# A three-stage decoder block on 8 cores: fp32 turns issued as transposes, a new order of all engines in the last stage, and one scaling moved to GpSimd

## The chip, the cores and the metric

One Trainium2 chip, eight cores, the same program on each over its own share of the batch; the cores do not talk to each other. The time is that of the slowest core, in device microseconds (us). The engines are PE (TensorE, with its weight loads PEld), DVE (VectorE), ACT (ScalarE), POOL (GpSimd) and SP (DMA issue). Each works through its own list of instructions in order and waits on semaphores.

## The reference

`x` is (128, 128, 256) fp32, `ctx` likewise. Three blocks follow one another, each with a residual and a layer norm:

```python
x = layernorm(x + self_attention(x))        # 16 heads of 16, with bias table; Wq Wk Wv Wo
x = layernorm(x + cross_attention(x, ctx))  # q from x; k, v from ctx; 16 heads of 16; Wout
gate, y = fp4_linear(x, w_gate), fp4_linear(x, w_up)   # 256 -> 704
x = layernorm(x + fp4_linear(silu(gate) * y, w_down))  # 704 -> 256

def fp4_quant_dequant(x):                   # blocks of 16 along the last dim
    scale = max(max(abs(xb)) / 6, 1e-12)
    q = GRID[searchsorted(MID, abs(xb / scale))] * sign(xb) * scale
```

The products are wanted in fp32 accuracy, and the rounding to the fp4 grid needs it.

## The kernel before

**Tiles and stages.** A core has 16 tiles of 128 tokens by 256. Stage 1 (some 150 us) does self attention of all tiles and fills the rounded FFN weights. Its output goes through DRAM because the reference folds heads and batch. Stage 2 does all the rest, and everything below is about stage 2.

**Split matmuls.** A value in fp32 is split into two fp16 parts, high and low, and a product is the sum of three fp16 products (`PARTS`). To split a turned (transposed) activation, PE turns it in fp32 into PSUM, ACT copies it out as the fp16 high part, PE takes the high part off in PSUM (`take_off`, a matmul with a negative identity), and ACT copies the rest as the low part.

**Two ways to turn.** `turn` issues `pe.transpose` (used for att, ct, ctx, the maxima). `turn_whole` issues `pe.matmul` with the identity as moving operand; it is used for x1, xq and h, where an accumulation must follow in the same bank.

**Rounds.** Stage 2 is a software pipeline written out by hand: `for r in range(TILES + 7)` on PE and DVE and POOL, `TILES + 8` on ACT. In round r PE works for tile r (output projection of self attention), r-2 and r-1 (x1, queries), r-3 (scores, softmax, attention), r-4 (cross output projection), r-5 (gate and up), r-6 and r-7 (h, down projection). The order of the calls in each engine's loop body is the order of its list. Keys and values of memory tiles 8 to 15 (`more_keys_values`, "kv" below) are made in the first rounds of stage 2.

**PE's tiled work.** In cross attention a head group lies in 32 rows of the array: `first_scores` (8 matmuls a pair), `tile_products` (24 a pair), `shift_scores` (2 a pair, 512 columns) use a 32-row part of the array each, `attend_tile` a 32-column part; all else uses the whole array. The scores of tile r-3 are two pairs of banks, pair 0 and pair 1.

**DVE's chains.** `Rounding` is the fp4 rounding: maxima, nudge, reciprocal, divide, exponents, constants, add, take off, then a last product by the block scales: `dequantise_x` writes xq, and for h `dve.tensor_tensor(blocks(hq...), blocks(tg), spread(hs))` (L1428) writes hq, for which PE's `turn_hq` waits. The norms take bn_stats and bn_aggr on DVE, `rsqrt_var` on POOL (add eps into var, power into rstd), and then ACT (x1, output) or DVE (`normalise_x2`).

**PSUM.** Eight banks: 0 to 3 are `scores`, 4 to 7 are `work`. Every result has a fixed bank, shared with others in time; a producer waits on the semaphore of the last reader.

Of the kernel before, what the change touches and what calls it, by code (L numbers as in the profile page):

```python
# [41 lines left out]
MEM_TILES = {"last maxima": range(0, 1), "exponentials": range(1, 2), "context": range(2, 3), "attention": range(3, 8)}  # L42
PIECES = 12
# [7 lines left out]
for _name, _width in (("ident", P), ("parity", 2), ("gates", 4), ("bq_bk", 2 * D), ("bv", D), ("bias", 2 * P),  # L51
# [16 lines left out]
    "xq_c xt_ps_c xq_high xt_rest_c xq_low gate0 up0 gate1 up1 tanh0 tanh1 gated0 gated1 h0 h1 hq "  # L68
# [63 lines left out]
def build(nc, xt, x, ctxt, w_self, w_cross, w_ffn, small, out):  # L132
# [3 lines left out]
    with es:  # L136
# [119 lines left out]
        def at_bank(n):  # L256

            return scores[:, n, :] if n < GROUPS else bank[n - GROUPS]

# [69 lines left out]
        def _(engine):  # L329
# [175 lines left out]
            def bank_group(g):  # L505

                return at_bank(2 + g) if g < 2 else at_bank(4 + g)

            def more_keys_values(t, to, freed, count):

                pe.wait_ge(s["mem_split"], t + 1)
                pe.wait_ge(s[freed], count)
# [18 lines left out]
            def turn_attention(t):  # L531
                if tile(t):
                    pe.wait_ge(s["att_in" + str(t % 2)], 16 * (t // 2 + 1))
                    if t == 4:
                        pe.wait_ge(s["k_low"], 14)
                    elif t == 5:
                        pe.wait_ge(s["sum_n"], 1)
                    else:
                        at_least(pe, "h0", t - 5)
                    turn(at_bank(5), att[:, t % 2, :], KC).then_inc(s["cn_ps_o"], 1)  # L540

            def project_attention(t):
                if tile(t):
                    if t == 0:
                        pe.wait_ge(s["k_low"], 7)
                    elif t == 3:
                        pe.wait_ge(s["k_low"], 12)
                    elif t < 5:
                        pe.wait_ge(s["sum_o"], t)
                    else:  # L550
                        pe.wait_ge(s["gated0"], t - 4)
                    pe.wait_ge(s["cn_o"], t + 1)
                    by_token_biased(at_bank(4), no.cn, wself[:, 3, :, :], out_bias[:, 0, :]).then_inc(s["wo_o"], 1)

            def turn_x1(t):
                if tile(t):
                    at_least(pe, "h1", t - 3)
                    pe.wait_ge(s["x1"], t + 1)
                    turn_whole(at_bank(3), x1[:, t % 4, :], KC).then_inc(s["xt_ps_b"], 1)

            def rest_of_x1(t):
                if tile(t):
                    pe.wait_ge(s["x1_high"], t + 1)
                    take_off(at_bank(3), neg_ident[:, 0, :], flat(xt16_b[:, 0, :, :]), D).then_inc(s["xt_rest_b"], 1)

            def project_queries(t):
                if tile(t):
                    at_least(pe, "gated1", t - 2)
                    pe.wait_ge(s["x1_low"], t + 1)
                    heads_project(at_bank(0), wcross16, xt16_b, 0, KC, False, True).then_inc(s["q_ps_b"], 1)  # L570

            def rest_of_queries(t):
                if tile(t):
                    pe.wait_ge(s["q_b"], t + 1)
                    for m in range(2):
                        ins = pe.matmul(at_bank(0)[:, 0:KC * P], neg_ident[:, 1, :], flat(a.q[:, t % 2, 0, m, :, :]),
# [3 lines left out]
            def first_scores(t, pair):  # L580
                if tile(t):
                    pe.wait_ge(s["k_low"], 10 if t < 10 else TILES)
                    if pair:
                        at_least(pe, "h_low", t - 3)
                    else:
                        at_least(pe, "h1", t - 2)
                        pe.wait_ge(s["x1_low"], min(t + 2, TILES))
# [8 lines left out]
            def turn_tile_maxima(t):  # L596
                if tile(t):
                    pe.wait_ge(s["q_low_b"], t + 1)
                    pe.wait_ge(s["max_b0"], t + 1)
                    turn_maxima(at_bank(0)).then_inc(s["mt_ps_b"], 1)  # L600

            def tile_products(t, pair):
                if tile(t):
                    pe.wait_ge(s["q_low_b"], t + 1)
                    pe.wait_ge(s["max_b" + str(pair)], t + 1)
# [16 lines left out]
            def attend_tile(t, pair):  # L622
                if tile(t):
                    pe.wait_ge(s["exp_b" + str(pair)], t + 1)
                    ins = attend(at_bank(2), pair, t % 2)
# [3 lines left out]
            def turn_attended(t):  # L629
                if tile(t):  # L630
                    pe.wait_ge(s["ct_b"], t + 1)
                    turn(at_bank(2), a.ct, 4).then_inc(s["tok_b"], 1)

            def turn_context(t):
                if tile(t):
                    at_least(pe, "cn_o", min(t + 5, TILES))
                    pe.wait_ge(s["ctxn_b"], t + 1)
                    turn(at_bank(5), flat(a.ctx[:, t % 2]), KC).then_inc(s["cn_ps_n"], 1)

            def project_context(t):  # L640
                if tile(t):
                    pe.wait_ge(s["cn_n"], t + 1)
                    by_token_biased(at_bank(5), nb.cn, wcross[:, 3, :, :], out_bias[:, 1, :]).then_inc(s["wo_n"], 1)

            def turn_xq(t):
                if tile(t):
                    pe.wait_ge(s["xq_c"], t + 1)
                    turn_whole(at_bank(4), xq, KC).then_inc(s["xt_ps_c"], 1)

            def rest_of_xq(t):  # L650
                if tile(t):
                    pe.wait_ge(s["xq_high"], t + 1)
                    take_off(at_bank(4), neg_ident[:, 0, :], flat(xqt16[:, 0, :, :]), D).then_inc(s["xt_rest_c"], 1)

            def gate_or_up(t, half, kind):

                at = kind * I + half * HALF
                by_token_split(at_bank(((4, 5), (0, 3))[half][kind]), xqt16, lambda part, c: wgu[:, part, c, at:at + HALF], HALF)\
# [7 lines left out]
            def up(t, half):  # L666
                if tile(t):
                    if half:
                        pe.wait_ge(s["exp_b0"], min(t + 3, TILES))
                    else:  # L670
                        pe.wait_ge(s["sum_n"], min(t + 2, TILES))
                    gate_or_up(t, half, 1)

            def turn_hq(t):
                if tile(t):
                    pe.wait_ge(s["hq"], t + 1)
                    turn_whole(work[:, 2:4, :].rearrange("p b n -> p (b n)"), hq, IC).then_inc(s["ht_ps"], 1)

            def rest_of_hq(t):
                if tile(t):  # L680
                    pe.wait_ge(s["h_high"], t + 1)
                    take_off(work[:, 2:4, :].rearrange("p b n -> p (b n)"), neg_ident[:, 2, :], hqt16[:, 0, :], IP)\
                        .then_inc(s["ht_rest"], 1)

            def down(t, parts):
                if tile(t):
                    for n in parts:
                        h_part, w_part = PARTS[n]
                        if n == 0:
                            at_least(pe, "sum_f", t)  # L690
                            if t == 0:
                                pe.wait_ge(s["k_low"], TILES)
                        pe.wait_ge(s[("h_high", "h_low")[h_part]], t + 1)
                        for c in range(IC):
                            ins = pe.matmul(at_bank(1)[:, 0:D], hqt16[:, h_part, c * P:(c + 1) * P], wdn[:, w_part, c, :],
# [4 lines left out]
            for r in range(TILES + 7):  # L700
                turn_attention(r)
                if r == 3:
                    more_keys_values(11, at_bank(4), "sum_o", 3)
                rest_of_hq(r - 7)
                if r == 6:
                    more_keys_values(15, at_bank(1), "k_low", 15)
                if r == 2:
                    more_keys_values(10, at_bank(1), "k_low", 8)
                down(r - 7, (0, 1))
                first_scores(r - 3, 1)  # L710
                rest_of_x1(r - 2)
                turn_xq(r - 5)
                if r == 1:
                    more_keys_values(9, at_bank(2), "k_low", 8)
                turn_context(r - 4)
                rest_of_queries(r - 3)
                first_scores(r - 3, 0)
                down(r - 7, (2,))
                rest_of_xq(r - 5)
                project_context(r - 4)  # L720
                if r == 3:
                    more_keys_values(12, at_bank(1), "k_low", 11)
                gate(r - 5, 0)
                turn_tile_maxima(r - 3)
                tile_products(r - 3, 1)
                up(r - 5, 0)
                tile_products(r - 3, 0)
                shift_scores(r - 3, 0)
                if r == 3:
                    more_keys_values(13, at_bank(5), "cn_o", 4)  # L730
                gate(r - 5, 1)
                shift_scores(r - 3, 1)
                project_attention(r)
                up(r - 5, 1)
                if r == 4:
                    more_keys_values(14, at_bank(1), "k_low", 13)
# [772 lines left out]
```

## Time and profile before

| what | us |
|---|---|
| median of 3 runs (457.08 to 457.30) | 457.23 |
| the profiled execution, its own time | 457.41 |
| its span on the slowest core (core 5) | 455.3 |
| spans of the eight cores | 449.9 to 455.3 |
| stage 2 begins (first turn of att) | 155.6 |

The execution's time is 2.1 us more than the span of its slowest core. In the page, "busy" of PE is from the start of the first to the modelled end of the last of overlapping matmuls, so what a group of matmuls takes of PE's time is read as the distance from its start to the start of the next group in the timeline, not as its duration.

### The profile page before, as it was taken

To read this page: it belongs to the slowest core of one execution; us is meant where nothing else is said; L and a number is where in the kernel's file an instruction comes from. 1 tells how busy PE (TensorE), PEld (TensorE's weight loads), DVE (VectorE), ACT (ScalarE), POOL (GpSimd) and SP (SyncE) were. 2 spreads that over 40 slices of the span, in tenths; PEclk is the share of its full clock that TensorE was granted. 3 is DMA by queue.
4 is the path that set the end of the run, shared out by engine and by line. 5 is a ranking of instruction groups with operands and counts; after the bars stand their busy time and mean duration, and the time that the engine had idled before them with its cause. 6 is when DMAs were issued, how large, how long until landed. Compare 5 with 4: busy or idle time off the path is not lost.

```text
span 455.3 us, 13954 instructions; the slowest of 8 cores (449.9 to 455.3 us)
## 1 busy us (share of the span) xinstructions
PE 419.2 (92%) x5908; PEld 315.1 (69%) x5908; DVE 364.9 (80%) x855; ACT 288.7 (63%) x563; POOL 102.3 (22%) x197
## 2 busy tenths in 40 slices
PE   1699999999999899999999999999999999999664
PEld 1466767676667787877787787787787687777452
DVE  3689999999854345779889888989989989998980
ACT  2278888889897578755655655655655665564322
POOL 1124242322111341222122222123123121212110
PEclk9999999999999999999999999999999999999985
DMA  7941212121282220000000010010000000000000
GB/s 168 336 174 15 24 14 26 14 26 14 25 199 26 48 71 24 26 24 14 13 24 26 13 36 25 13 37 24 14 24 13 14 13 4 13 13 14 12 12 23
DMA packets 42302, 18.78 MB, mean 41 GB/s; under 512 B 34048, under 2 KB 40192, under 8 KB 42112
## 3 DMA queue, kind: packets, MB, share of 16 engines
q1 hardware_dynamic: 42240, 17.90, 16.3%
q8 instruction: 46, 0.75, 0.7%
q14 instruction: 16, 0.13, 0.1%
HBM read 13.70 MB, written 4.19 MB: 39 GB/s over the span
## 4 chain that ended last, share of the span: by engine, by line
PE 62%; DVE 25%; ACT 5%; DMA 4%; issue 3%; POOL 0%; SPq 0%; DVEq 0%; POOLq 0%; ACTq 0%
PE work L96 30%; PE scores L96 29%; DVE mx L120 7%; DVE q L117 3%; PE scores L99 2%; DMA xt_a<-xt 2%; DVE wnorm L114 2%; ACT scores L102 2%; DMA wraw<-ctxt 2%; PE work L99 2%; DVE wmagic L111 1%; DVE ctx L114 1%; DVE tg L114 1%; DVE v L117 1%; DVE wblock L120 1%
## 5 line engine op out<-in xcount | busy, mean ns | idle before, releaser
L102 ACT ACTIVATE e<-scores 128x1024 f32<-128x1024 f32 x48 | 47.8, 1043 | 23.8 <-PE scores L96 23.8
L120 DVE TENSOR_REDUCE mx<-scores 128x8 bf16<-128x1024 f32 x48 | 57.3, 1225 | 3.3 <-PE scores L96 3.2
L102 ACT ACTIVATE hqt<-work 128x768 f16<-128x768 f32 x32 | 26.0, 811 | 32.0 <-PE work L96 32.0
L102 ACT ACTIVATE scores<-bias_kq 128x1024 f32<-128x1024 f32 x32 | 32.8, 1024 | 16.5 <-DVE mx L120 16.4
L96 PE MATMUL scores<-wdn,hqt 128*128 128x256 f16 x288 | 38.4, 282 | 0.0
L96 PE MATMUL work<-wgu,xqt 128*128 128x352 f16 x192 | 33.7, 313 | 0.5 <-ACT xqt L102 0.5
L114 POOL TENSOR_TENSOR var_n<-mv_n,eps 128x1 f32<-128x1 f32 x16 | 11.6, 724 | 99.4 <-DVE mv_n L129 99.4
L96 PE MATMUL scores<-wgu,xqt 128*128 128x352 f16 x192 | 33.7, 313 | 0.0
L96 PEld LDWEIGHTS scores<-wdn,hqt 128*128 128x128 f16 x288 | 28.2, 101 | 6.9 <-issue 0.3
L96 PE MATMUL work<-xt_a,wself 128*128 128x128 f16 x384 | 31.2, 231 | 0.0
L96 PE MATMUL work<-small_sb,hq 128*128 128x128 f32 x192 | 26.9, 292 | 3.9 <-DVE hq L114 3.9
L96 PEld LDWEIGHTS work<-small_sb,hq 128*128 128x128 f32 x192 | 23.9, 200 | 7.2 <-DVE hq L114 4.5
L114 DVE TENSOR_TENSOR tg<-tg,hm 128x704 f32<-128x704 f32 x32 | 28.4, 887 | 0.1
L102 ACT ACTIVATE q<-scores,qk_scale 128x256 f16<-128x256 f32 x64 | 26.7, 473 | 0.4
L96 PEld LDWEIGHTS work<-xt_a,wself 128*128 128x128 f16 x384 | 26.5, 104 | 0.0
L96 PEld LDWEIGHTS scores<-wgu,xqt 128*128 128x128 f16 x192 | 17.4, 98 | 13.0 <-issue 3.7
L114 POOL TENSOR_TENSOR wnorm<-wnorm,wmagic 128x384 f32<-128x384 f32 x12 | 11.0, 915 | 65.9 <-DVE wnorm L114 65.9
L102 ACT ACTIVATE ct<-scores 128x512 f32<-128x512 f32 x16 | 9.6, 598 | 25.4 <-PE scores L96 25.4
L120 DVE TENSOR_REDUCE mx<-work 128x8 bf16<-128x1024 f32 x16 | 19.7, 1230 | 7.4 <-PE work L96 7.4
L96 PEld LDWEIGHTS work<-wgu,xqt 128*128 128x128 f16 x192 | 17.5, 98 | 11.1 <-ACT xqt L102 0.7
L96 PE MATMUL scores<-bias_qk,ident 128*128 128x512 f16 x64 | 20.1, 397 | 3.5 <-ACT e L102 2.2
L114 POOL TENSOR_TENSOR var_o<-mv_o,eps 128x1 f32<-128x1 f32 x16 | 4.2, 260 | 84.4 <-DVE mv_o L129 84.4
(182 smaller groups left out, 1107.7 us busy)
## 6 DMA issues: line engine op xcount, KB each, us to landing
wraw<-w_ffn SPq DMA_DIRECT2D x3, 768.0 KB, 12.1
xt_a<-xt SPq DMA_DIRECT2D x4, 512.0 KB, 13.9
x_o<-x SPq DMA_DIRECT2D x16, 128.0 KB, 2.0
ctx_dram<-ctx SPq DMA_DIRECT2D x16, 128.0 KB, 3.2
wraw<-ctxt SPq DMA_DIRECT2D x4, 512.0 KB, 8.6
att<-ctx_dram SPq DMA_DIRECT2D x16, 128.0 KB, 2.0
out<-y_sb SPq DMA_DIRECT2D x16, 128.0 KB, 1.7
wself<-w_self SPq DMA_DIRECT2D x2, 512.0 KB, 9.3
```

What stands on the lines that cost most here:

```text
L96: return self.carry(self.engine.matmul(*a, **k))
L99: return self.carry(self.engine.transpose(*a, **k))
L102: return self.carry(self.engine.activation(*a, **k))
L111: return self.carry(self.engine.tensor_scalar(*a, **k))
L114: return self.carry(self.engine.tensor_tensor(*a, **k))
L117: return self.carry(self.engine.scalar_tensor_tensor(*a, **k))
L120: return self.carry(self.engine.tensor_reduce(*a, **k))
```

## The change

It touches stage 2 alone. (1) `turn_whole` passes `is_transpose=True`. (2) Each engine's loop body is written in another order, with other banks (table `BANK`) and the waits that these banks need. (3) The product that writes hq is taken from DVE and is `scale_h` on POOL, at the end of POOL's round; DVE's `h_take_off` signals it by a new semaphore `rounded`. (4) Some steps are one round later: `turn_x1`, `turn_hq`, `turn_attended` and the second up projection.

```diff
+BANK = {"att": 4, "h": 6, "tok": 0, "pair0": 4, "pair1": 2, "x1": 7, "cn": 6, "won": 6, "woo": 6, "xq": 0, "mt": 7,
+        "gate0": 7, "up0": 4, "gate1": 0, "up1": 3, "q": 1, "down": 1, "ct": 7, "kv8": 2, "kv9": 0, "kv10": 3,
+        "kv11": 0, "kv12": 1, "kv13": 0, "kv14": 1, "kv15": 5}
...
             def turn_whole(to, src, n):
                 for c in range(n):
-                    ins = pe.matmul(to[:, c * P:(c + 1) * P], src[:, c * P:(c + 1) * P], ident, start=(c % 4 == 0), stop=True,
-                                    skip_group_check=True)
+                    ins = pe.matmul(to[:, c * P:(c + 1) * P], src[:, c * P:(c + 1) * P], ident, is_transpose=True,
+                                    start=(c % 4 == 0), stop=True, skip_group_check=True)
...
             def turn_tile_maxima(t):
                 if tile(t):
-                    pe.wait_ge(s["q_low_b"], t + 1)
+                    pe.wait_ge(s["x1_low"], min(t + 2, TILES))
                     pe.wait_ge(s["max_b0"], t + 1)
+                    pe.wait_ge(s["max_b1"], t + 1)
...
             def turn_hq(t):
                 if tile(t):
+                    pe.wait_ge(s["sum_o"], min(t + 7, TILES))
+                    pe.wait_ge(s["ct_b"], min(t + 4, TILES))
+                    if t >= TILES - 3:
+                        pe.wait_ge(s["gated0"], min(t + 2, TILES))
                     pe.wait_ge(s["hq"], t + 1)
...
+            def scale_h(t):
+                if tile(t):
+                    pool.wait_ge(s["rounded"], t + 1)
+                    at_least(pool, "ht_ps", t)
+                    pool.tensor_tensor(blocks(hq[:, 0:I]), blocks(tg[:, :]), spread(hs[:, t % 2, :]), ALU.mult)\
+                        .then_inc(s["hq"], 1)
+
             for r in range(TILES + 7):
                 first_norm(r)
...
+                second_norm(r - 3)
+                if r == 4:
+                    low_of_mem(15)
+                scale_h(r - 5)
...
+            def h_take_off(t):
+                if tile(t):
+                    ready(round_h.done)
+                    dve.tensor_tensor(tg[:, :], tg[:, :], hm[:, :], ALU.subtract).then_inc(s["rounded"], 1)
...
-                    dve.tensor_tensor(blocks(hq[:, 0:I]), blocks(tg[:, :]), spread(hs[:, hd % 2, :]), ALU.mult)\
-                       .then_inc(s["hq"], 1)
```

The new order, at the places that matter. **PE, a round of the middle, before**, from the gate projection on. `wgu,xqt` are gate and up projections, `ident_bf,mx` is the turn of the maxima, `q,xt_a` the score products (keys lie in xt_a), `mt,minus` the shifts, `wself,cn_o` the projection of self attention, `e,v` attention, `small_sb,hq` the turn of h (an fp32 instruction counts once here):

```order
L96 MATMUL work<-wgu,xqt 128x352 x6
L99 MATMUL scores<-ident_bf,mx 128x128 x4
L96 MATMUL work<-q,xt_a 128x128 x24
L96 MATMUL work<-wgu,xqt 128x352 x6
L96 MATMUL scores<-q,xt_a 128x128 x24
L96 MATMUL scores<-mt,minus 128x512 x2
L96 MATMUL scores<-wgu,xqt 128x352 x6
L96 MATMUL work<-mt,minus 128x512 x2
L96 MATMUL work<-out_bias,ones 128x256
L96 MATMUL work<-wself,cn_o 128x256 x2
L96 MATMUL scores<-wgu,xqt 128x352 x6
L96 MATMUL scores<-e,v 32x128 x16
```

**The same stretch of the change:**

```order
L102 MATMUL work<-ident_bf,mx 128x128 x4
L99 MATMUL scores<-q,xt_a 128x128 x24
L99 MATMUL work<-q,xt_a 128x128 x24
L99 MATMUL work<-mt,minus 128x512 x2
L99 MATMUL scores<-mt,minus 128x512 x2
L99 MATMUL work<-wgu,xqt 128x352 x6
L99 MATMUL work<-out_bias,ones 128x256
L99 MATMUL work<-wself,cn_o 128x256 x2
L99 MATMUL work<-wgu,xqt 128x352 x6
L99 MATMUL scores<-xt_b,wcross 128x128 x12
L99 MATMUL scores<-wgu,xqt 128x352 x6
L99 MATMUL work<-e,v 32x128 x16
```

Products and shifts now stand together, and the three FFN projections behind them. **PE, the head of the round in the change**, with what each row waits for; `q,neg_ident` belongs to the queries' low part, `ct` is attention's result, `xt_a,q` the first scores, `hqt,neg_ident` the take-off of h, `wdn,hqt` the down projection:

```order
L99 MATMUL scores<-q,neg_ident 128x256 [waits q_b]
L99 MATMUL work<-small_sb,hq 128x128 [waits sum_o,ct_b,hq]
L102 MATMUL scores<-small_sb,ct 128x128 [waits gated1]
L99 MATMUL work<-xt_a,q 128x128 [waits cn_o]
L99 MATMUL work<-xt_a,q 128x128 x7
L99 MATMUL scores<-xt_a,q 128x128 [waits h1]
L99 MATMUL scores<-xt_a,q 128x128 x7
L99 MATMUL work<-hqt,neg_ident 128x512 [waits h_high]
L99 MATMUL work<-hqt,neg_ident 128x256
L99 MATMUL scores<-wdn,hqt 128x256 x12
L99 MATMUL work<-small_sb,x 128x128 [waits h_low,x1]
```

The two first scores, before on either side of the turns of xq and ctx, now follow each other, and the turn of h stands only two short groups ahead of its own take-off's wait. **DVE before**, from the sums of the norm of x2 (`mv_n`) on:

```order
L129 BN_AGGR mv_n<-st_n 128x2 [waits dve_step]
L114 TENSOR_TENSOR tg<-tg,hm 128x704 [waits dve_step]
L117 SCALAR_TENSOR_TENSOR r_f<-scores,x 128x256 [waits y,down_c]
L114 TENSOR_TENSOR tg<-tg,hm 128x704 [waits dve_step]
L117 SCALAR_TENSOR_TENSOR hh<-th,work 128x352 [waits tanh0]
L114 TENSOR_TENSOR hq<-tg,hs 128x704 [waits dve_step,ht_ps]
L111 TENSOR_SCALAR x<-r_n,mv_n,rstd_n 128x256 [waits rstd_n]
L114 TENSOR_TENSOR hh<-hh,work 128x352 [waits gated0,up0]
```

**DVE in the change, from the same instruction:**

```order
L132 BN_AGGR mv_n<-st_n 128x2 [waits dve_step]
L120 SCALAR_TENSOR_TENSOR r_f<-scores,x 128x256 [waits y,down_c]
L117 TENSOR_TENSOR tg<-tg,hm 128x704 [waits dve_step]
L114 TENSOR_SCALAR x<-r_n,mv_n,rstd_n 128x256 [waits rstd_n]
L123 TENSOR_REDUCE xs_c<-x 128x16 [waits dve_step]
L120 SCALAR_TENSOR_TENSOR hh<-th,work 128x352 [waits tanh0]
```

Between the sums and the step that needs POOL's rstd_n there stood five instructions, and now there are two. **POOL's round in the change:**

```order
L117 TENSOR_TENSOR var_n<-mv_n,eps 128x1 [waits stat_n]
L117 TENSOR_TENSOR rstd_n<-var_n,neg_half 128x1 [waits pool_step]
L117 TENSOR_TENSOR hq<-tg,hs 128x704 [waits rounded,ht_ps]
L117 TENSOR_TENSOR var_o<-mv_o,eps 128x1 [waits x1,stat_o]
L117 TENSOR_TENSOR rstd_o<-var_o,neg_half 128x1 [waits pool_step]
```

The product for hq is new there, behind the norm of x2 and ahead of the next round's first norm.

## Rows read from the trace of the kernel before

**Rows 1.** Windows: stretch, length, busy us by engine, granted clock, DMA.
```profile
155.60:217.00 61.40, 59.75 (x816) 46.94 (x814) 41.85 (x103) 41.45 (x98) 16.11 (x34) 1.00 0.11 32
...
250.60:351.50 100.90, 100.90 (x1216) 76.50 (x1215) 88.52 (x216) 61.74 (x127) 22.52 (x50) 1.00 0.08 22
...
368.30:413.30 45.00, 45.00 (x565) 33.32 (x562) 41.78 (x98) 26.96 (x54) 8.40 (x17) 1.00 0.03 10
...
424.20:435.30 11.10, 8.39 (x62) 6.13 (x61) 10.91 (x27) 3.81 (x7) 1.83 (x5) 1.00 0.04 13
...
441.60:455.30 13.70, 7.59 (x32) 5.50 (x32) 1.52 (x5) 2.71 (x4) 2.00 (x6) 0.50 0.05 19
```

**Rows 2.** Timeline of PE, one round: start, us, engine, line, instruction.
```profile
247.57 1.60 PE L96 MATMUL work<-small_sb,hq 128*128 128x128 f32 x12
249.01 0.83 PE L96 MATMUL scores<-xt_b,wcross 128*128 128x128 f16 x12
249.68 0.66 PE L96 MATMUL scores<-small_sb,x 128*128 128x128 f32 x4
250.18 0.60 PE L99 MATMUL scores<-small_sb,ct 128*128 128x128 f32 x4
250.62 0.38 PE L99 MATMUL work<-small_sb,att 128*128 128x128 f32 x2
...
253.02 0.61 PE L96 MATMUL work<-small_sb,xq 128*128 128x128 f32 x4
253.47 0.38 PE L99 MATMUL work<-small_sb,ctx 128*128 128x128 f32 x2
...
256.07 1.06 PE L96 MATMUL work<-wgu,xqt 128*128 128x352 f16 x6
256.97 0.39 PE L99 MATMUL scores<-ident_bf,mx 128*128 128x128 bf16 x4
257.29 0.84 PE L96 MATMUL work<-q,xt_a 32*128 32x128 f16 x24
258.06 1.07 PE L96 MATMUL work<-wgu,xqt 128*128 128x352 f16 x6
259.06 0.84 PE L96 MATMUL scores<-q,xt_a 32*128 32x128 f16 x24
259.74 0.38 PE L96 MATMUL scores<-mt,minus 32*128 32x512 bf16 x2
```

**Rows 3.** Tiles ct and xq: records of each form over 16 tiles.
```profile
L99 PE MATMUL scores<-small_sb,ct x64: 272/273/278, 177.5 to 413.1; 128*128 128x128 f32 x64
L96 PE MATMUL work<-small_sb,xq x64: 275/275/377, 188.8 to 428.7; 128*128 128x128 f32 x64
```

**Rows 4.** Groups by form: DVE's scaling and maxima, a scaling on POOL.
```profile
L114 DVE TENSOR_TENSOR hq<-tg,hs 128x704 f32<-128x704 f32 x16 | 14.2, 885 | 0.1
L120 DVE TENSOR_REDUCE mx<-scores 128x8 bf16<-128x1024 f32 x48 | 57.3, 1225 | 3.3 <-PE scores L96 3.2
L114 POOL TENSOR_TENSOR wnorm<-wnorm,wblock 128x384 f32<-128x384 f32 x12 | 10.1, 839 | 0.9
```

**Rows 5.** POOL's norm of x2: ns min/median/max over all tiles.
```profile
L114 POOL TENSOR_TENSOR var_n<-mv_n,eps x16: 190/800/802, 182.2 to 419.4; 128x1 f32<-128x1 f32 x16
L114 POOL TENSOR_TENSOR rstd_n<-var_n,neg_half x16: 548/548/1208, 182.5 to 420.3; 128x1 f32<-128x1 f32 x16
```

**Rows 6.** Timeline of DVE around that norm in one round.
```profile
307.69 0.17 DVE L129 BATCH_NORM_AGGREGATE mv_n<-st_n 128x2 f32<-128x6 f32 x1
307.81 0.89 DVE L114 TENSOR_TENSOR tg<-tg,hm 128x704 f32<-128x704 f32 x1
```

**Rows 7.** Timeline of ACT and PE late in stage 2.
```profile
424.25 0.81 ACT L102 ACTIVATE hqt<-work 128x768 f16<-128x768 f32 x1 [2.97 <-PE work L96]
...
425.12 0.50 PE L96 MATMUL work<-hqt,neg_ident 128*128 128x512 f16 x2 [0.90 <-ACT hqt L102]
...
441.62 2.93 PE L96 MATMUL work<-small_sb,hq 128*128 128x128 f32 x12 [2.97 <-DVE hq L114]
```

More of the change, by code:

```diff
@@ L254, in tile, with at_bank, at_banks @@
             return 0 <= t < TILES
-        def at_bank(n):
+        def at_bank(name):
+            n = BANK[name]
             return scores[:, n, :] if n < GROUPS else bank[n - GROUPS]
+        def at_banks(name):
+            first, src = BANK[name] % GROUPS, (scores, work)[BANK[name] // GROUPS]
+            return src[:, first:first + 2, :].rearrange("p b n -> p (b n)")
         def fill_target(part, f):
@@ L1252, in _, with stats, __init__ @@
+                def stats(self, t, side=0):
+                    if tile(t):
+                        ready(self.halves)
+                        dve.bn_aggr(self.t.mv[:, side, :], self.t.st[:, :]).then_inc(s["stat_" + self.name], 1)
             class Rounding:
-                def __init__(self, tiny, norm, magic):
+                def __init__(self, tiny, norm, magic, nudged, inverse, src):
                     self.tiny, self.norm, self.magic = tiny, norm, magic
-                def maxima(self, src, nudged):
-                    self.nudged = nudged
-                    self.done = mark(dve.tensor_reduce(nudged, blocks(src), AX_X, ALU.max, apply_absolute_value=True))
@@ new lines, in maxima, with nudge @@
+                def maxima(self, t):
+                    if tile(t):
+                        self.done = mark(dve.tensor_reduce(self.nudged(t), blocks(self.src(t)), AX_X, ALU.max,
+                                                           apply_absolute_value=True))
+                def nudge(self, t):
+                    if tile(t):
+                        ready(self.done)
+                        self.done = mark(dve.tensor_scalar(self.nudged(t), self.nudged(t), NUDGE / 6.0, self.tiny,
+                                                           ALU.mult, ALU.max))
@@ new lines, in reciprocal, with divide @@
+                def reciprocal(self, t):
+                    if tile(t):
+                        ready(self.done)
+                        self.done = mark(dve.reciprocal(self.inverse, self.nudged(t)))
+                def divide(self, t):
+                    if tile(t):
+                        ready(self.done)
+                        self.done = mark(dve.tensor_tensor(blocks(self.norm), blocks(self.src(t)), spread(self.inverse),
+                                                           ALU.mult))
@@ L1288, in _, with add, take_off @@
+                def add(self, t):
+                    if tile(t):
+                        ready(self.done)
+                        self.done = mark(dve.tensor_tensor(self.norm, self.norm, self.magic, ALU.add))
+                def take_off(self, t):
+                    if tile(t):
+                        ready(self.done)
+                        self.done = mark(dve.tensor_tensor(self.norm, self.norm, self.magic, ALU.subtract))
             norm_o, norm_n, norm_f = Norm("o", no), Norm("n", nb), Norm("f", nf)
-            round_x = Rounding(NUDGE * TINY, xn_c[:, :], xm_c[:, :])
@@ L1335, in normalise_x2, with x_maxima @@
                                                           nb.rstd[:, 0:1], ALU.subtract, ALU.mult))
+            def x_maxima(t):
+                if tile(t):
+                    ready(round_x.done)
+                    round_x.maxima(t)
             def dequantise_x(t):
@@ L1341, in dequantise_x, with h_maxima @@
                        .then_inc(s["xq_c"], 1)
+            def h_maxima(t):
+                if tile(t):
+                    dve.wait_ge(s["h0"], t + 1)
+                    dve.wait_ge(s["h1"], t + 1)
+                    round_h.maxima(t)
             def times_gate(t, half):
@@ L1354, in times_up, with h_divide @@
                     h = hh[:, t % 2, half * HALF:(half + 1) * HALF]
-                    dve.tensor_tensor(h, h, at_bank((5, 3)[half])[:, 0:HALF], ALU.mult).then_inc(s["h" + str(half)], 1)
+                    dve.tensor_tensor(h, h, at_bank("up" + str(half))[:, 0:HALF], ALU.mult).then_inc(s["h" + str(half)], 1)
+            def h_divide(t):
+                if tile(t):
+                    if t >= TILES - 2:
+                        dve.wait_ge(s["hq"], t)
+                    round_h.divide(t)
```

443 lines of the change are left out of this document (199 added, 244 removed).

## The prediction

> **What bounds the kernel now.** I read the windows of stage 2 first. From 250.60 to 351.50 lie six rounds in 100.9 us, 16.8 us each, and PE is busy in all of it at clock 1.00, while DVE has 88.52 us, 14.75 a round, and ACT and POOL far less [rows 1]. The same holds to 413.3. So about twelve rounds are PE's own list, and DVE stands 2 us a round behind it. In the first 61.4 us of the stage PE lacks 1.65 us. After 413 the roles change: from 424.20 to 435.30 DVE is busy in 10.91 of 11.10 us and PE in 8.39. The last 13.7 us run at granted clock 0.50, the lower level of 1.2 GHz; they follow 2.97 us in which PE waited for hq [rows 1, 7].
>
> Then I read PE's timeline of one round for what each group costs: the distance from its start to the next start. The turn of h is 12 records in 1.44 us (247.57 to 249.01), x1 4 in 0.50, xq 4 in 0.45, but ct, issued as a transpose, 4 in 0.44 and these 4 are four blocks, where the 4 of xq are two [rows 2]. Over 16 tiles ct has 64 records for 4 blocks a tile, xq 64 for 2 [rows 3]: an fp32 matmul passes twice, a transpose once, both at about 0.11 us a record. The same timeline gives the second cost. Six matmuls of 352 columns take 0.90 us when a whole-array group follows (256.07 to 256.97) and 1.00 when tiled products follow (258.06 to 259.06). Twenty-four products take 0.77 when a whole-array group follows (257.29 to 258.06), 0.68 when tiled shifts follow (259.06 to 259.74) [rows 2]. So going into tiled work and out of it costs about 0.1 us each way.
>
> **The turns.** Per tile h goes from 1.44 to 6 x 0.11 = 0.66, x1 from 0.50 to 0.22, xq from 0.45 to 0.22: 0.78 + 0.28 + 0.23 = 1.29 us. Bounds: 0, if the flag changed nothing (the ct records speak against it), and 1.35.
>
> **The grouping.** In the lists, a round of before has five separate stretches of row-tiled work (two first scores, products of pair 1, products and shifts of pair 0, shifts of pair 1); in the change there are two. Three fewer, at 2 x 0.107: 0.64 us. Bounds 0 and 0.7.
>
> **One round.** 16.79 - 1.29 - 0.64 = 14.86 us of PE work. I laid the change's list of PE out from 0 to 14.86 with these durations and checked each wait against the lists of the others. The closest is the take-off of h. The turn of h ends at 2.0; ACT first copies the queries' low part, then the high part of h for 0.81, until 3.0 to 3.1, and PE follows 0.06 later (424.25 + 0.81 to 425.12 [rows 7]); PE is there at 3.07. I take 0.06, bounds 0 and 0.4. The next: the turn of the maxima now waits for both maxima and stands at 7.2. DVE can pass its up product only after PE's second up projection, now at 0.22 to 1.12 of the next round; from there to the second maxima are two reductions of 1.23 [rows 4] and seven shorter instructions, at most 5 us, so it is done at 6.1: 1.1 us to spare. The banks' other waits have 0.5 us and more. So a round is 14.93, and rounds 8 to 15 gain 8 x 1.86 = **14.9 us**.
>
> **The scaling.** DVE loses 16 x 0.885, some 0.80 a round since starts overlap, and would be at 13.9. On POOL a like product takes 839 ns for 384 columns [rows 4]; for 704 that is 1.54 in proportion and 1.4 with a fixed part of 0.19 (the unblocked 128x1 sum [rows 5]); I take 1.45. It is hidden in a round: hq is wanted by PE more than 3 us later. What the new order adds on DVE is a wait. Behind the sums of the norm now come only r_f and the take-off, 1.14 us in all, ahead of x2, which needs rstd_n. POOL's var_n takes 800 ns in the middle though 190 are possible, and in those rounds DVE's 0.89 us subtraction of two operands in SBUF starts just before it (307.81) [rows 5, 6]. In the change it is the power that falls under this subtraction. It ends some 0.4 after it, so x2 comes at 1.85 in place of 1.26: 0.6 us of wait. DVE's round is then 14.5 at most, still under PE's 14.93: priced at nothing, covered by 0.4 us; if the cover is gone, each tenth costs about 1.3 us over the run.
>
> The Trainium skill (SBUF — State Buffer, Who interferes with whom) says that GpSimd and a DVE instruction with two SBUF inputs exclude each other for the whole instruction. The trace agrees in the 800 against 190 ns. By that rule scale_h, 1.45 us long, could hold DVE up by as much a round; but in the change DVE's next four us after rounded hold no such instruction until the divide of x. By the rule with a collision in every round the sum would be about 12 us worse, and that is a rival below.
>
> **The first rounds (0 to 7, 78.2 us).** Work taken out or put a round later, by the durations above: x1 eight turns at 0.50 to six at 0.22, 2.7; xq three, 0.7; h two at 1.44 to one at 0.66, 2.2; one turn of ct and one up projection later, 1.4; five tiles of grouping, 3.2: 10.2. Against it new idle time: in rounds 3 to 5 little lies between the scores and the turn of the maxima (two reductions, 2.4 us), and between shifts and attention, where ACT takes two exponentials, only two projections; I count 3.2 us, an estimate, bounds 1 and 5. Net **7.0 us**.
>
> **Rounds 16 to 18 (45.0 us).** The same list less the parts of finished tiles: 13.7 + 13.7 + 12.7 = 40.1, which gives 4.9. This includes paying for what came later. **4.9 us.**
>
> **The drain (413.3 to the end, 42.0 us).** Rounds 19 to 21 are DVE's. Each saves the 0.8 of the scaling, 2.4; each of the last chains gets POOL's 1.45 plus hand-over in place of 0.885, which counts once at the end, 0.7; the rstd wait, 0.6; the turns and up projections that moved a round later are now on the path between tiles, 2.1; and the last turn of h, at the low clock, shrinks from 2.93 to 1.5 [rows 7], 1.4. Net **0.4 us**, bounds -2.5 and +3.
>
> **Sum.** 14.9 + 7.0 + 4.9 + 0.4 = 27.2. The profiled execution took 457.4, 0.2 above the median of 457.23, so 457.3 - 27.2 gives about **430**; I say 430.5, since the small waits can only add.
>
> **Rivals.**
> A, as above, 427 to 434.
> B, the grouping pays nothing, or a new wait of 0.6 a round shows (take-off of h, maxima, x1 behind h_low): 16 x 0.64 = 10 us back, 437 to 441. For it: the round has one place with no slack. Against: both pairs of equal groups show the tenth.
> C, the clock. In rounds 20 and 21 the turn of h stands between two waits of PE. Before, 2.97 us of waiting went ahead of the fall to 0.50; if the rest of rounds 20 and 21 ran at that level, some 5 us of PE work would take twice as long, partly under DVE: 3 to 5 us, 434 to 436. For it: more waiting around fewer matmuls. Against: rounds 19 and 20 of before with waits of 0.9 kept 1.00. The Trainium skill (TensorE: Matmul & The Clock Gate, Part 4: PE-mode transpose) says that transposes do not count as PE being busy in the usual way, which would make this fall likelier; the middle with its turns of ct, att and ctx at clock 1.00 does not show it.
> D, DVE becomes the bound: scale_h holds it up by 1.45 in most rounds, or ACT's tanh comes late: 14.5 + 1.3 = 15.8 a round, 0.9 x 11 = 10 to 20 us back, 440 to 450.
> E, the flag does not halve the passes: 16 x 1.29 = 20.6 back, 451.
> F, slower. PE's turn of the maxima waits for DVE, which waits for PE's up projection: a loop. Every us by which DVE's stretch between them grows beyond the 1.1 spare goes on the round. From 1.1 + 1.93 = 3.0 us it is worse than 16.79; with 3.5 (scale_h ahead of POOL's norms in its queue, and these ahead of x2), 0.5 x 11 = 5 us, 462. Against: POOL has 3.75 us of work in 16.8.
>
> **How the numbers follow.** A 62%, B 14%, C 8%, D 7%, E 3%, F 5%, no difference 1%. The likeliest gives 430.5. 427 to 439 holds A, C and the lower half of B, less the tails of A; I leave 2 in 10 outside. A measurement of this kernel tells 0.2% (0.9 us) from no change. Faster is A to E, 0.94; F gives 0.05; within 0.2% 0.01.
>
> **What would show it.** Records of the turn of h 96 in place of 192, of x1 and xq 32 each in place of 64, six of h in 0.66 us. Rounds of 14.9 us with PE without idle time, or short waits for hqt alone. The six up or gate matmuls followed by attention alone at 1.00. DVE at 13.9 busy with 0.6 us ahead of x for rstd_n. POOL's hq near 1.45 us. In rounds 3 to 5 waits of PE for mx and e. The last turn at half clock in 1.5. The prediction is wrong if DVE's idle time vanishes in the middle, if PE waits for DVE at mx, or if PE's clock is under 1.00 before the last round.

## The result and the profile after

The changed kernel takes 441.46 us (median of 4 runs, 440.95 to 442.59) against 457.15 for the kernel before on the same chip (456.57 to 457.30). The ratio is 0.966, with an interval of 0.964 to 0.968: faster by 15.7 us. The forecast was 430.5 with a range of 427 to 439. The sign is right; the size is off by 11 us, and the time lies 2.5 us outside the range. Runs in which one die was held at a lower clock are left out of every median.

The page of the profile after, its span and its first and fourth parts:

```profile
span 439.6 us, 13652 instructions; the slowest of 8 cores (435.5 to 439.6 us)
PE 389.2 (89%) x5748; PEld 293.0 (67%) x5748; DVE 365.8 (83%) x839; ACT 288.5 (66%) x563; POOL 119.9 (27%) x213
DVE 62%; PE 15%; issue 8%; ACT 7%; POOL 6%; DMA 2%; SPq 0%; DVEq 0%; POOLq 0%; ACTq 0%
```

PE has less to do than before (389.2 us against 419.2). DVE has not, although its 16 products of 0.885 us [rows 4] are gone: 365.8 against 364.9. The chain that ended last, which was 62% PE and 25% DVE, is now 62% DVE. The windows by stretch (start:end, length, busy us of each engine, granted clock, share of DMA, GB/s); the second is rounds 8 to 15, the third 16 to 18, the rest the drain:

```profile
154.70:226.60 71.90, 67.50 (x967) 52.36 (x966) 53.44 (x125) 50.16 (x117) 19.03 (x38) 1.00 0.10 29
226.60:348.90 122.30, 117.64 (x1541) 91.57 (x1537) 118.21 (x279) 81.92 (x168) 38.60 (x72) 1.00 0.08 25
348.90:394.00 45.10, 39.88 (x544) 30.06 (x540) 43.43 (x100) 27.35 (x53) 12.50 (x21) 1.00 0.03 10
394.00:404.50 10.50, 9.56 (x67) 6.87 (x60) 8.32 (x23) 4.21 (x8) 1.45 (x5) 0.86 0.04 13
404.50:418.70 14.20, 9.54 (x66) 6.09 (x64) 13.45 (x31) 4.26 (x8) 4.91 (x7) 1.00 0.03 10
418.70:427.50 8.80, 5.00 (x26) 3.38 (x26) 6.58 (x13) 2.11 (x3) 2.39 (x6) 0.81 0.05 16
427.50:439.60 12.10, 6.06 (x26) 3.86 (x26) 1.03 (x3) 2.71 (x4) 1.93 (x6) 0.65 0.06 22
```

These answer to [rows 1]. In rounds 8 to 15 DVE is busy in 118.21 of 122.30 us and PE lacks 4.7. Before, PE was busy in all of a middle round. Where DVE's time went is told by two groups, and by the tile x over all 16 tiles (ns: min, median, max):

```profile
L114 DVE TENSOR_SCALAR x<-r_n,mv_n,rstd_n 128x256 f32<-128x256 f32 x16 | 21.4, 1340 | 7.7 <-POOL rstd_n L117 7.7
L117 POOL TENSOR_TENSOR hq<-tg,hs 128x704 f32<-128x704 f32 x16 | 22.1, 1382 | 12.9 <-DVE tg L117 12.9
L114 DVE TENSOR_SCALAR x<-r_n,mv_n,rstd_n x16: 414/1468/1523, 181.9 to 405.6; 128x256 f32<-128x256 f32 x16
```

The normalisation x2 took 407 ns in the median before (404 to 750); it takes 1468 now. DVE, POOL and PE in one round show what stands beside it (start us, us, engine, instruction, idle time before it and what ended it):

```profile
298.09 0.88 DVE L117 TENSOR_TENSOR tg<-tg,hm 128x704 f32<-128x704 f32 x1
299.41 1.47 DVE L114 TENSOR_SCALAR x<-r_n,mv_n,rstd_n 128x256 f32<-128x256 f32 x1 [0.44 <-POOL rstd_n L117]
300.91 0.42 DVE L123 TENSOR_REDUCE xs_c<-x 128x16 f32<-128x256 f32 x1
301.25 0.51 DVE L120 SCALAR_TENSOR_TENSOR hh<-th,work 128x352 f32<-128x352 f32 x1
```

```profile
297.95 0.19 POOL L117 TENSOR_TENSOR var_n<-mv_n,eps 128x1 f32<-128x1 f32 x1 [5.79 <-DVE mv_n L132]
298.21 1.16 POOL L117 TENSOR_TENSOR rstd_n<-var_n,neg_half 128x1 f32<-128x1 f32 x1
299.35 1.38 POOL L117 TENSOR_TENSOR hq<-tg,hs 128x704 f32<-128x704 f32 x1
```

```profile
300.17 1.06 PE L99 MATMUL scores<-wgu,xqt 128*128 128x352 f16 x6
301.81 1.08 PE L99 MATMUL work<-e,v 128*32 128x128 f32 x32 [0.59 <-DVE hh L120]
```

Read it from POOL. The power that gives rstd_n ends at 299.37. Two things waited for it: POOL's own product hq, next in its list, and DVE's x2. Both start then, at most 0.07 us apart, in each of the 14 rounds that hold both (tiles 0 and 1 are normalised before the first hq, and their x2 takes 0.41), because the end of one instruction releases both. x2 ends 0.15 us after hq does. Behind x2 in DVE's list stands the gate product (hh at 301.25), and the attention of PE, which needs its bank, waits 0.59 us for that.

The stretches, in us, as forecast and as measured in the versions that follow (e1 and so on are the experiments below):

| | to first attention's turn | rounds 0 to 7 | 8 to 15 (one) | 16 to 18 | drain to the span's end |
|---|---|---|---|---|---|
| before | 155.6 | 78.2 | 134.4 (16.8) | 45.0 | 42.0 |
| forecast | | 71.2 | 119.4 (14.93) | 40.1 | 41.6 |
| after | 154.7 | 71.9 | 122.3 (15.3) | 45.1 | 45.6 |
| e1, scale on DVE | 155.6 | 71.8 | 117.4 (14.7) | 43.3 | 42.7 |
| e2, x2 later | 155.9 | 71.8 | 116.7 (14.6) | 41.3 | 44.5 |
| e5, half the scale | 155.0 | 71.3 | 116.9 (14.6) | 43.3 | 42.0 |

With before's 155.6 the forecast's span is 427.9. The difference of 11.7 to 439.6 is -0.9 ahead of stage 2, 0.7 in the first rounds, 2.9 in rounds 8 to 15, 5.0 in 16 to 18 and 4.0 in the drain. The border between the last two stretches is only a place in PE's list: from round 16 to the span's end it is 81.7 as forecast, 90.7 after, 86.0 in e1 and 85.8 in e2.

### The profile page after: what moved, and what is told of

It is laid out like the page before. It is cut to its first block, busy times and chain, and to the rows that moved or that the text cites. A ratio compares the mean times of both kernels' runs of the same rounds, so it can differ in the third digit from the quotient of the medians.

```text
span 439.6 us, 13652 instructions; the slowest of 8 cores (435.5 to 439.6 us)
## 1 busy us (share of the span) xinstructions
PE 389.2 (89%) x5748; PEld 293.0 (67%) x5748; DVE 365.8 (83%) x839; ACT 288.5 (66%) x563; POOL 119.9 (27%) x213
## 4 chain that ended last, share of the span: by engine, by line
DVE 62%; PE 15%; issue 8%; ACT 7%; POOL 6%; DMA 2%; SPq 0%; DVEq 0%; POOLq 0%; ACTq 0%
DVE mx L123 14%; PE work L99 8%; PE scores L99 7%; DVE x L114 5%; POOL rstd_n L117 4%; DVE tg L117 3%; DVE q L120 3%; DVE ctx L117 3%; DVE hh L120 3%; DVE hm L114 3%; DVE hs L123 3%; DVE xn_c L117 2%; ACT scores L105 2%; DMA xt_a<-xt 2%; DVE wnorm L117 2%
## 5 line engine op out<-in xcount | busy, mean ns | idle before, releaser
L99 PE MATMUL work<-e,v 128*32 128x128 f32 x1024 | 35.3, 277 | 10.1 <-DVE hh L120 9.7
L99 PE MATMUL scores<-wdn,hqt 128*128 128x256 f16 x288 | 39.9, 290 | 0.0
L105 ACT ACTIVATE q<-scores,qk_scale 128x256 f16<-128x256 f32 x64 | 26.8, 471 | 16.9 <-PE scores L99 16.8
L99 PEld LDWEIGHTS work<-e,v 128*32 128x32 f32 x1024 | 26.0, 110 | 17.4 <-DVE hh L120 14.0
L99 PEld LDWEIGHTS scores<-wdn,hqt 128*128 128x128 f16 x288 | 30.0, 104 | 6.7 <-issue 0.3
L105 ACT ACTIVATE ct<-work 128x512 f32<-128x512 f32 x32 | 18.8, 589 | 19.1 <-PE work L99 18.9
L117 POOL TENSOR_TENSOR var_n<-mv_n,eps 128x1 f32<-128x1 f32 x16 | 3.6, 228 | 96.7 <-DVE mv_n L132 96.7
L114 DVE TENSOR_SCALAR x<-r_n,mv_n,rstd_n 128x256 f32<-128x256 f32 x16 | 21.4, 1340 | 7.7 <-POOL rstd_n L117 7.7
L99 PEld LDWEIGHTS work<-wgu,xqt 128*128 128x128 f16 x192 | 17.2, 98 | 14.9 <-issue 3.7
L117 POOL TENSOR_TENSOR hq<-tg,hs 128x704 f32<-128x704 f32 x16 | 22.1, 1382 | 12.9 <-DVE tg L117 12.9
## 6 DMA issues: line engine op xcount, KB each, us to landing
wraw<-w_ffn SPq DMA_DIRECT2D x3, 768.0 KB, 15.3
xt_a<-xt SPq DMA_DIRECT2D x4, 512.0 KB, 14.7
```

The lines of the kernel that those rows point to most:

```text
L99: return self.carry(self.engine.matmul(*a, **k))
L105: return self.carry(self.engine.activation(*a, **k))
L114: return self.carry(self.engine.tensor_scalar(*a, **k))
L117: return self.carry(self.engine.tensor_tensor(*a, **k))
```

## The experiments

**Theory:** POOL's hq holds x2 up, and DVE, with it, becomes the bound. **Rival:** PE's new list itself is longer than 14.9, or the new order's loops through DVE cost the time, wherever the scaling is done.

**e1, the scaling back on DVE.** In the changed kernel:

```
 POOL:                low_of_mem(15)
-                scale_h(r - 5)
 DVE:                 h_take_off(r - 5)
+                scale_h_dve(r - 5)
```

> The change, but with the product that writes hq back on DVE, right behind h's take-off; POOL has only its norms. Theory (collision): DVE's x2 takes 1.47 us in the change in place of 0.41 because POOL's hq product (1.38 us) starts just ahead of it and holds it up. Then here x2 is back at 0.41, its wait of 0.44 for rstd_n is covered by the 0.8 of the product, DVE's round is 15.34 - 1.06 - 0.44 + 0.80 = 14.6, PE bounds the rounds at 14.9, and the time is 433 to 435. Rival (order): the round of 15.34 comes from DVE's new order and its waits, whoever scales h; then DVE's round grows by 0.8 less 0.4 of covered wait to 15.7 and the time is 446 to 450.

Measured: 432.23 us (431.76 to 432.90), ratio 0.947 (0.945 to 0.948). DVE has 0.88 us more a tile to do, and the kernel is 9.2 us faster than with the scaling on POOL. The tile x over all tiles:

```profile
L114 DVE TENSOR_SCALAR x<-r_n,mv_n,rstd_n x16: 406/409/415, 182.9 to 398.6; 128x256 f32<-128x256 f32 x16
```

No x2 is held up. Of the 8.8 us between the spans 4.9 lie in rounds 8 to 15, 1.8 in 16 to 18 and 2.9 in the drain, and 0.9 goes the other way ahead of stage 2. The rival falls: with the same order of PE the round is 14.7. The time is 0.8 us below the range of the theory. In rounds 8 to 15 PE is busy in all but 1.2 us:

```profile
227.40:344.80 117.40, 116.22 (x1541) 90.97 (x1538) 115.66 (x285) 82.01 (x168) 27.79 (x64) 1.00 0.08 26
```

**e2, POOL keeps the scaling, x2 stands behind the up product.** Now hq lies beside DVE instructions of one SBUF tensor and one PSUM tensor:

```
+                times_gate(r - 4, 0)
+                norm_f.half_stats(r - 6)
+                times_up(r - 4, 0)
                 normalise_x2(r - 3)
-                times_gate(r - 4, 0)      (and below it: half_stats, times_up)
```

> The change, with DVE's x2 and its block maxima put behind the gate product, the sums of the last norm and the up product of half 0; hq stays on POOL. Theory (collision): the three steps that read PSUM or only one operand run under POOL's product, x2 starts 1.2 us later and is held up by 0.5 us at most, the wait for rstd_n is gone: DVE's round 15.34 - 0.44 - 0.6 to 1.0 = about 14.1, PE bounds at 14.9; 433 to 436. Rival (order; the x2 instruction is slow of itself in this program): x2 stays at 1.47, only the 0.44 is gained, 14.9 to 15.0 a round as well but x2 still 1.47: told apart by the duration of x2, and 437 to 439.

Measured: 431.48 us (430.49 to 431.65), ratio 0.944 (0.942 to 0.946). DVE and POOL in one round:

```profile
282.56 0.51 DVE L120 SCALAR_TENSOR_TENSOR hh<-th,work 128x352 f32<-128x352 f32 x1
283.00 0.42 DVE L129 BATCH_NORM_STATS2 st_f<-r_f 128x6 f32<-128x256 f32 x1
283.38 0.52 DVE L117 TENSOR_TENSOR hh<-hh,work 128x352 f32<-128x352 f32 x1
283.82 0.74 DVE L114 TENSOR_SCALAR x<-r_n,mv_n,rstd_n 128x256 f32<-128x256 f32 x1
```

```profile
283.03 1.38 POOL L117 TENSOR_TENSOR hq<-tg,hs 128x704 f32<-128x704 f32 x1
```

The up product, which starts and ends within hq, takes 0.52 us as ever. The gate product ends as hq begins and is no test; one in the last rounds of the changed kernel (418.37) starts within an hq (417.32 to 418.71) and takes 0.49. Sums of a norm, with one input in SBUF, start within that hq too (417.52) and take 0.42 as elsewhere. x2, which in the round shown starts within hq, again ends 0.15 us after it (284.56 against 284.41). So the hold-up belongs to what DVE runs, not to POOL being busy, and what was lost can be had back without taking the work off POOL. The gain was larger than that theory expected, by 1.5 us against the lower end. PE has no idle time in rounds 8 to 15, and DVE is nearly as busy (115.20):

```profile
227.65:344.30 116.65, 116.63 (x1541) 91.75 (x1538) 115.20 (x280) 81.92 (x168) 38.60 (x72) 1.00 0.09 26
```

**e5, the product over half of h** (the other half is set to zero once; that half of the computation is left out):

```
-  pool.tensor_tensor(blocks(hq[:, 0:I]), blocks(tg[:, :]), spread(hs[:, t % 2, :]), ALU.mult)
+  pool.tensor_tensor(blocks(hq[:, 0:HALF]), blocks(tg[:, 0:HALF]), spread(hs[:, t % 2, 0:HALF // BLK]), ALU.mult)
```

> The change, with POOL's product over 352 of the 704 columns of h only; the other half of hq is left at zero, so that half of h is missing from the result. Theory (collision): POOL's product takes 0.79 us, x2 0.41 + 0.47 = 0.88, the round 15.34 - 0.59 = 14.9 at PE's bound; 435 to 437. Rival (no collision): x2 stays at 1.47, 441.

Measured: 430.17 us (430.03 to 430.27), ratio 0.942 (0.941 to 0.943). POOL's product and DVE's x:

```profile
L117 POOL TENSOR_TENSOR hq<-tg,hs x16: 779/782/788, 207.5 to 415.5; 128x352 f32<-128x352 f32 x16
L114 DVE TENSOR_SCALAR x<-r_n,mv_n,rstd_n x16: 415/867/921, 182.3 to 396.5; 128x256 f32<-128x256 f32 x16
```

This is the dose: without hq x2 takes 0.41 us, with 0.78 us of hq 0.87, with 1.38 us of hq 1.47. The length follows POOL's in full. The time does not follow in proportion: half the dose costs nothing in rounds 8 to 15 (116.9 against 117.4 without), since there PE's list hides it. My expectation of 435 to 437 had laid the cost out evenly, and missed.

**e4, the changed kernel without the transposes' flag.**

```
-  ins = pe.matmul(to[...], src[...], ident, is_transpose=True, start=(c % 4 == 0), ...)
+  ins = pe.matmul(to[...], src[...], ident, start=(c % 4 == 0), ...)
```

> The change without the transpose flag on x1, xq and h. If turns and grouping are worth what was priced and DVE now bounds the round, PE's list is 14.93 + 1.29 = 16.2 a round against DVE's 15.34: the round is 16.2, 0.9 longer, and the time 441.5 + 11 x 0.9 + some 3 in the first and last rounds = 452 to 456. If PE were the bound of the change, the whole 20.6 us would come back: 462.

Measured: 444.81 us (444.22 to 446.24), ratio 0.975 (0.973 to 0.977). The flag is worth 3.3 us in the changed kernel, not the 11 to 15 expected: without it a round is 15.62 (PE's list), with it 15.34 (DVE's). What the flag takes off PE is bounded by DVE in exactly this version. The expectation missed because it took PE's list without the flag as 16.2.

**e3, the flag alone on the kernel before.** The same edit the other way round, in the kernel before.

> The kernel before, with only the transpose flag on x1, xq and h. Theory: h goes from 1.44 to 0.66, x1 and xq from about 0.47 to 0.22, so PE's round goes from 16.8 to 15.6, and since DVE has 14.75 us of work a round in that order with 0.9 to spare, most of it is seen: 16 x 1.2 less what the drain hides = 15 to 18 us, 440 to 442. Rival (DVE's waits in the old order take it back): rounds of 16.2, 447 to 450.

Measured: 438.47 us in the median of three runs (438.22 to 439.82), ratio 0.963 (0.961 to 0.965). One line gives at least as much as the whole change: the two intervals, 0.961 to 0.965 and 0.964 to 0.968, barely touch. It is 1.5 us below the theory's range. A middle round falls from 16.79 to 15.56, by 1.23. A window of seven such rounds:

```profile
231.75:340.62 108.87, 108.87 (x1347) 80.37 (x1345) 103.00 (x253) 71.07 (x149) 30.57 (x57) 1.00 0.08 25
```

PE is busy in all of it, and DVE in 103.00 of 108.87: 0.8 us a round of room, where the changed order, flag included, gives DVE none.

**e8, e1 without the flag,** so that order and flag stand in all four combinations with the scaling on DVE.

> The version of the change with hq on DVE (432.2), without the transpose flag. Theory: PE's list is the bound there, so the flag is worth its whole price: rounds go from 14.55 to 15.65, the time to 432 + 16 x 1.13 less a few us in the drain = 445 to 448, the same middle rounds as the change without the flag (444.8), since at 15.6 a round the collision on DVE is covered. Rival (the flag's price depends on who scales h through something else than DVE's bound): the cost stays near the 3.3 us seen in the change, 435 to 437.

Measured: 443.69 us (443.23 to 444.29), ratio 0.973 (0.971 to 0.975). Its round is 15.62, as expected; the time is 1.3 us below the theory's range.

| us | without flag | with flag |
|---|---|---|
| order of before, scale on DVE | 456 to 457 | 438.5 (e3) |
| order of the change, scale on DVE | 443.7 (e8) | 432.2 (e1) |
| order of the change, scale on POOL | 444.8 (e4) | 441.5 (after) |
| the same, x2 later | | 431.5 (e2) |

So the change is 18 us from the flag, 6 from the order on top of it, and 9 lost by the scaling on POOL in front of x2. Taken in the other turn the shares differ: the order alone gives some 12 us (e8) and the flag on top of it 11.5 (e1), likely because each shortens PE's list until DVE's comes near. Without the flag the move to POOL costs some 1 us, hardly clear of the noise (0.973 to 0.977 against 0.971 to 0.975), since PE then still covers DVE.

**e6, the two shifts side by side in the kernel before,** one stretch of tiled work less:

```
                 shift_scores(r - 3, 0)
+                shift_scores(r - 3, 1)
                 gate(r - 5, 1)
-                shift_scores(r - 3, 1)
```

> The kernel before, with one move on PE: the shift of pair 1 stands right behind that of pair 0, ahead of the gate projection, so that a round has one stretch of row-tiled work less. Theory (each way into and out of such a stretch costs about 0.1 us, and neighbours of different rows overlap): 0.2 to 0.35 us a round over 16 rounds, 3.3 to 5 us faster, 452 to 453. Rival (the gap is not a cost of the switch): no change, 456 to 457.

Measured: 451.02 us (450.38 to 451.35), ratio 0.989 (0.988 to 0.991); the round is 16.37, so 0.42 less for one stretch, where the forecast had 0.21. PE shows why:

```profile
337.93 0.73 PE L96 MATMUL scores<-q,xt_a 32*128 32x128 f16 x20
338.45 0.39 PE L96 MATMUL work<-mt,minus 32*128 32x512 bf16 x2
338.50 0.27 PE L96 MATMUL scores<-q,xt_a 32*128 32x128 f16 x4
338.61 0.38 PE L96 MATMUL scores<-mt,minus 32*128 32x512 bf16 x2
338.92 1.07 PE L96 MATMUL scores<-wgu,xqt 128*128 128x352 f16 x6
339.82 0.27 PE L96 MATMUL work<-out_bias,ones 128*128 128x256 f16 x1
```

The shift of pair 1, 512 columns on other rows of the array, starts at 338.45, before the last products of pair 0 at 338.50. Both shifts and their products are done within 0.99 us of 337.93; before, such products and one shift took 1.00 (259.06 to 260.06) and the other shift 0.32 more. That is 0.33 of the 0.42; the other 0.1 is the gate projection, followed after 0.90 in place of 1.00, now that no tiled work follows. The time is 1.0 us below the theory's range.

**e7, e2 for rounds 0 to 17, and in the last rounds the change's order with the scaling on DVE.** It was to bring e1's shorter drain to e2.

> A candidate for the best version: x2 later and hq on POOL in rounds 0 to 17, where 43.3 us of rounds 16 to 18 became 41.3 in that version, and from round 18 on DVE's order of the change with hq scaled on DVE, whose drain took 42.7 us against 44.5. Theory (collision in the middle, POOL's longer chain in the drain): 429 to 430. Rival (the two drains differ only because of where the rounds before them ended): no gain, 431 to 432.

Measured: 431.3 us in the median of four runs (431.18 to 431.60), ratio 0.946 (0.945 to 0.948). No gain over e2: the rival held. The drain is 44.4 us, as in e2.

## Why the prediction was wrong

**The scaling: this is the step that failed.** The prediction says "DVE's next four us after rounded hold no such instruction until the divide of x" and prices the move at nothing. I had looked for instructions with two SBUF tensors alone. x2 has one, and two scalars by address, and is held up for all of hq, by 1.06 us a round (1.47 against 0.41): [rows 5, 6] showed the exclusion on POOL's side only, and in the middle of the trace before POOL is idle beside x2, so that its 0.41 us said nothing of a collision. Yet the trace before holds the price, once. The tile's own row has a maximum of 750 ns, and the timelines of DVE and of POOL of the kernel before show where it is:

```profile
L111 DVE TENSOR_SCALAR x<-r_n,mv_n,rstd_n x16: 404/407/750, 183.1 to 422.5; 128x256 f32<-128x256 f32 x16
```

```profile
193.76 0.75 DVE L111 TENSOR_SCALAR x<-r_n,mv_n,rstd_n 128x256 f32<-128x256 f32 x1 [0.33 <-POOL rstd_n L114]
```

```profile
193.17 0.55 POOL L114 TENSOR_TENSOR rstd_n<-var_n,neg_half 128x1 f32<-128x1 f32 x1
193.69 0.67 POOL L114 TENSOR_TENSOR mem<-wraw,mem 128x256 f16<-128x256 f32 x1
```

A POOL product of 0.67 us stands right behind the power, x2 waits for that power, both start 0.07 us apart, and x2 ends 0.15 us after the product (194.51 against 194.36). It is the changed kernel's round in small. The lesson is to ask of a row with a wide spread which of its instances is the long one. The prediction put a collision in every round at about 12 us; the change less e2 is 10.0. Two of its own signs of being wrong came too: DVE is busy in 118.21 of 122.30 us in the middle, and PE's clock is 0.86 as early as 394.0 to 404.5.

The Trainium skill (SBUF — State Buffer, Who interferes with whom) names tensor_scalar among the operations that can take the shared pair; in the prediction I drew on its line on two inputs only. The trace after agrees with that entry for x2 (1468 against 407 ns). Whether it is the two-port mode that does it here no run shows.

**Rival D had the mechanism, at 7%.** It said that scale_h holds DVE up and gives 15.8 a round, 440 to 450; measured 1.06 of hold-up and 15.34 a round, 441.5. DVE's sum from the forecast's own parts is 14.5 + 1.06 = 15.6. The wait for rstd_n was sized well: 7.7 us over 16 tiles, 0.48 each, against 0.6. So was POOL's hq: 1.38 against 1.45. The chance was low because the prediction found no instruction behind rounded that hq could hold up. And the collision is no matter of luck in each round: the end of rstd_n releases both. That 441.5 falls into D's 440 to 450 is in part luck, as D's round was 0.5 too long.

**The turns.** Records of h are 96 in place of 192, six of them in 0.66 us (272.66 to 273.32 below). Forecast 1.29 us a round; e3 shows 1.23, e8 against e1 15.62 - 14.55 = 1.07 in middle rounds.

**The grouping** was under-priced. PE's round in e2, where nothing holds it up, is 14.58 against the forecast's 14.86 of PE work. From 16.79 that is 2.21 less; with the 1.23 of e3 for the turns 0.98 is left for the grouping, against 0.64. Without the flag (e8) the order takes off 16.79 - 15.62 = 1.17. Whatever else the new order saves is in these two figures. The timeline of PE in that round, its tiled stretch:

```profile
272.66 0.82 PE L99 MATMUL work<-small_sb,hq 128*128 128x128 f32 x6
273.32 0.60 PE L102 MATMUL scores<-small_sb,ct 128*128 128x128 f32 x4
...
278.94 0.67 PE L99 MATMUL scores<-q,xt_a 32*128 32x128 f16 x18
279.41 0.23 PE L99 MATMUL work<-q,xt_a 32*128 32x128 f16 x2
279.46 0.22 PE L99 MATMUL scores<-q,xt_a 32*128 32x128 f16 x2
...
280.09 0.38 PE L99 MATMUL work<-mt,minus 32*128 32x512 bf16 x2
280.40 1.07 PE L99 MATMUL work<-wgu,xqt 128*128 128x352 f16 x6
281.31 0.27 PE L99 MATMUL work<-out_bias,ones 128*128 128x256 f16 x1
```

48 products and both shifts take 1.46 us (278.94 to 280.40). Before they were 0.77 and 0.68 [rows 2] and two shifts of 0.32, 2.09 in all; the shifts are read from the starts in the timeline of PE of the kernel before, the first from 259.74 to the first row here, the second between the next two:

```profile
260.06 1.07 PE L96 MATMUL scores<-wgu,xqt 128*128 128x352 f16 x6
261.06 0.39 PE L96 MATMUL work<-mt,minus 32*128 32x512 bf16 x2
261.38 0.28 PE L96 MATMUL work<-out_bias,ones 128*128 128x256 f16 x1
```

In the round of e2 the records of the two pairs alternate from 279.41: they run beside each other on different rows of the array. The forecast had taken grouping as fewer changes of mode only, 0.1 each way; those are there too (the six gate matmuls are followed after 0.91 in place of 1.00), and how the 0.63 us divide between the two no run shows.

**Rounds 0 to 7.** 71.2 forecast, 71.9 measured. The scaling starts late there and DVE has room (53.44 of 71.90 busy).

**Rounds 16 to 18.** 40.1 forecast, 45.1 measured; the second step that failed, and of another kind. I took PE's list (39.88 busy, so that was right) though [rows 1] show DVE at 41.78 busy there. Less 3 x 0.8, and with three waits of 0.6, that is 41.2: DVE was the bound even with no hold-up, and e2 has 41.3. Of the other 3.8 the hold-ups are 3 x 1.06 = 3.2. e1 without any, but with the products on DVE, has 43.3 with DVE busy in 42.64.

**The drain.** 41.6 forecast, 45.6 measured. PE waits for hq twice, and the last turn of h takes 1.39 us, most of it at the low clock, against 1.5 forecast (1.54 in e2, all of it at 0.50). Timeline of PE:

```profile
392.96 1.38 PE L99 MATMUL work<-e,v 128*32 128x128 f32 x32 [2.10 <-DVE hh L120]
...
418.76 0.87 PE L99 MATMUL work<-small_sb,hq 128*128 128x128 f32 x6 [1.50 <-POOL hq L117]
427.52 1.39 PE L99 MATMUL work<-small_sb,hq 128*128 128x128 f32 x6 [2.85 <-POOL hq L117]
```

A fall of the clock appears earlier too: it is 0.86 in 394.0 to 404.5, after PE waited 2.10 us for the gate product (first row). It is no sure effect of that wait: cores 0, 1, 5 and 7 have the same 2.10 us, and from 392 to 404 the clock stays 1.00 on cores 1, 2, 3, 6 and 7 and falls on 0, 4 and 5 only. The fall is of the kind of rival C, 8%, though a round or two earlier than C had it; the 0.81 of 418.7 to 427.5 is where C looked for it. e1 has 42.7, e5 42.0, e2 44.5 and e7 44.4. From round 16 on, e1, e2 and e7 agree (86.0, 85.8, 85.8), so the 2 us between their drains are what they differ the other way before it. With the hold-up it is 90.7, some 5 more. The 4 us by which all three exceed the forecast's 81.7 are not the scaling's; only the 1.1 to 1.2 us in rounds 16 to 18 are traced, to DVE's list as above, and the rest of it stays open. The cores' mean clocks in the profiled execution after run from 0.972 to 0.993, so part of it may be where on each core the clock falls.

**The sum.** e1 is the change as the forecast priced it, less the move to POOL: 432.2 against 430.5. e2 is the move without the hold-up: 431.5. So the rest of the sum stood to 1 or 2 us, partly because two misses cancel, rounds 8 to 15 shorter by 2 to 3 us and rounds 16 to 18 and the drain longer by 4.

## What to carry to other kernels

Before moving an element-wise product to GpSimd, write down which VectorE instruction is released by the same event or follows it within the product's length, and count a tensor_scalar from SBUF to SBUF as held up for all of it, and not only instructions with two SBUF tensors; put one with a PSUM operand there. Where a second engine stands at 88% of the bound, cutting the bound makes the second engine's list the price: sum both for every stretch, not for the middle alone. Try the smallest part of a large change alone; here one flag was worth at least as much as the whole.

## What was unexpected of the hardware

- tensor_scalar on 128x256 fp32 in SBUF, 0.41 us alone, ends 0.15 us after a 1.38 us GpSimd product that begins 0.06 us ahead of it. A tensor_tensor with one operand in PSUM (0.52 us), a scalar_tensor_tensor with one (0.49) and the sums of a norm with one input in SBUF (0.42), started within such a product, lose nothing.
- Matmuls of 32 rows on different rows of TensorE's array overlap when they stand side by side in its list: 0.63 us less for two pairs of products and shifts, the way out of tiled work included. Putting one pair of shifts together alone took 0.42 us off each round.
- At clock 1.00 an fp32 matmul against the identity costs two records of 0.11 us a block and its transpose one: 17 to 18 us over this kernel, for one flag.
